# The opening of a two-layer transformer kernel: its first jobs dealt anew on all engines

## The diff under test

No instruction's work changes; orders do. On TensorE the scores of slot 1 come ahead of V of job 1, slots 2 and 3 come together ahead of the bias row, and the first projection of job 2 moves from behind slot 4 to ahead of it; V of job 2 gets PSUM bank 2. On VectorE the second net's modulation is ahead of a `qk_lower`, and the low halves of job 1 and their cosines move later among the maxima; `qk_lower(2, 1)` leaves slot 6 for the end of the second step, and in the third step the cosine, the low halves, and the sums of job 4 each move a slot or so. On ScalarE the high halves of the gate weights leave the opening for slots 2 and 3 of the second step. On GpSimd one rope sum goes ahead of `add_row(0)`. On the sync queue the three weight loads (1 MB for `stage[1]` and `stage[2]`, 256 KB for `w1_out`) go later.

```diff
--- before.py
+++ after.py
@@ -228,6 +228,8 @@
         def bank_number(j, name):
 
             if name == "out" and j == JOBS - 2:
+                return 2
+            if name == "V" and j == OPENED - 1:
                 return 2
             if name == "q1" and j < OPENED:
                 return 1
@@ -693,22 +695,22 @@
             net_out(1)
             project_qk(1, 0)
             project_qk(1, 1)
+            pe.wait_ge(mods1, 2)
             scores(0, 0)
+            scores(0, 1)
             project_v(1)
-            pe.wait_ge(mods1, 2)
-            scores(0, 1)
             scores(0, 2)
+            scores(0, 3)
             pe.wait_ge(w1_in[3], 16)
             pe.wait_ge(mods, 1)
             bias_row(1, [w1_out[:, k, :] for k in range(KT)])
-            scores(0, 3)
+            project_qk(2, 0)
             pe.wait_ge(row_taken, 2)
             for k in range(4):
                 last = turn(o_bank[0:B, k * P:(k + 1) * P], mod[:, 4 + k // 2, k % 2, :])
             last.then_inc(gs_turned, 1)
             scores(0, 4)
             max_turn(0, 0)
-            project_qk(2, 0)
             scores(0, 5)
             project_qk(2, 1)
             scores(0, 6)
@@ -1049,8 +1051,7 @@
                         times_cos(2, 1)
                     if sl == 5:
                         low_half(1, 1)
-                    if sl == 6:
-                        qk_lower(2, 1)
+                qk_lower(2, 1)
 
             def third_step():
                 for sl in range(SLOTS):
@@ -1059,14 +1060,14 @@
                         times_cos(3, 0)
                     if sl == 1:
                         norm_o(0)
-                    if sl == 3:
+                    if sl == 2:
+                        times_cos(3, 1)
+                    if sl == 4:
                         qk_lower(3, 0)
-                        times_cos(3, 1)
                         attn_low(0)
-                    if sl == 4:
+                    if sl == 5:
                         sumsA(4)
                         moments(4, 0, n.msA, True)
-                    if sl == 5:
                         qk_lower(3, 1)
                         dve.wait_ge(gs_stored, 16)
                         add_res(0)
@@ -1244,24 +1245,24 @@
             qk_lower(0, 0)
             times_cos(0, 1)
             gain_and_shift()
+            net_mods(1)
             qk_lower(0, 1)
-            net_mods(1)
             maxima(0, 0)
             maxima(0, 1)
+            norm_lowA(2)
             maxima(0, 2)
             times_cos(1, 0)
             take_row(1)
             maxima(0, 3)
-            norm_lowA(2)
             maxima(0, 4)
-            qk_lower(1, 0)
-            maxima(0, 5)
+            times_cos(1, 1)
             dve.wait_ge(gs_turned, 1)
             V.tensor_copy(gs_part[0:B, :, :], o_bank[0:B, :].rearrange("b (t n) -> b t n", t=TT)).then_inc(gs_copied, 1)
-            times_cos(1, 1)
+            maxima(0, 5)
+            qk_lower(1, 0)
             maxima(0, 6)
+            maxima(0, 7)
             qk_lower(1, 1)
-            maxima(0, 7)
             sumsA(3)
             moments(3, 0, n.msA, True)
             second_step()
@@ -1451,6 +1452,9 @@
                         norm_highA(3)
                     if sl == 2:
                         qk_higher(2, 0)
+                        high_half(1, 0)
+                    if sl == 3:
+                        high_half(1, 1)
                     if sl == 4:
                         take_m(1, 0)
                         qk_bias(3, 0)
@@ -1605,7 +1609,6 @@
             qk_bias(0, 1)
             take_v(0)
             norm_highA(1)
-            high_half(1, 0)
             qk_higher(0, 0)
             build_stack_upper(0, 0)
             affineA(2)
@@ -1615,7 +1618,6 @@
             qk_bias(1, 1)
             take_v(1)
             norm_highA(2)
-            high_half(1, 1)
             qk_higher(1, 0)
             take_m(0, 0)
             build_stack_upper(1, 0)
@@ -1742,9 +1744,9 @@
             rope_sum(2, 0)
             rope_sum(2, 1)
             rope_sum(3, 0)
+            rope_sum(3, 1)
             pool.wait_ge(row_taken, 2)
             add_row(0)
-            rope_sum(3, 1)
             rootA(4)
             rootB(0)
             add_row(1)
@@ -1908,20 +1910,17 @@
             for r in range(STACKS):
                 ones_rows(r, ones_in)
             load_x(2)
-            sp.dma_start(stage[1], w_all[1]).then_inc(staged[1], 16)
-            sp.dma_start(w1_out[:, :, :], columns(w_all[4], 768, 1024)).then_inc(w1_in[3], 16)
             swap(0, 0)
             swap(0, 1)
             build_stack(0, 0)
+            sp.dma_start(w1_out[:, :, :], columns(w_all[4], 768, 1024)).then_inc(w1_in[3], 16)
             swap(1, 0)
             build_stack(0, 1)
             swap(1, 1)
             load_x(3)
-            sp.wait_ge(split_l[0], 2)
-            sp.wait_ge(row_made, 1)
-            sp.dma_start(stage[2], w_all[2]).then_inc(staged[2], 16)
+            max_rows(0, 0)
             build_stack(1, 0)
-            max_rows(0, 0)
+            sp.dma_start(stage[1], w_all[1]).then_inc(staged[1], 16)
             swap(2, 0)
             build_stack(1, 1)
             max_rows(0, 1)
@@ -1930,6 +1929,9 @@
             sp.dma_start(gs_rows, gs_part[0:B, :, :].rearrange("b t n -> b (t n)")).then_inc(gs_stored, 16)
             build_stack(2, 0)
             max_rows(1, 0)
+            sp.wait_ge(split_l[0], 2)
+            sp.wait_ge(row_made, 1)
+            sp.dma_start(stage[2], w_all[2]).then_inc(staged[2], 16)
             swap(3, 0)
             build_stack(2, 1)
             swap(3, 1)
```

## The program it belongs to

```python
# layer 0, for each batch element
nx = x * rsqrt(mean(x*x) + EPS) * weight * (1 + scale) + shift   # scale, shift: a small net on cond
q, k, v = nx @ wq + bq, nx @ wk + bk, nx @ wv + bv
q = q * cos + rotate_half(q) * sin;  k = k * cos + rotate_half(k) * sin
attn = softmax(q k^T / sqrt(16)) v
x = x + attn @ wo + bo
nx = norm again, with a second small net
x = x + gelu(nx @ w_gate) * (nx @ w_up) @ w_down
# layer 1: layer norm scaled by cond, one attention (no rope), projection, residual, layer norm, residual
```

## Baseline

| | before |
|---|---|
| time, median of 3 | 1810.34 us (1810.18 to 1810.74) |
| profiled execution, its own time | 1810.98 us |
| its span | 1809.2 us |
| granted TensorE clock, mean | 0.99 |
| TensorE busy | 1768.7 us (98%) |
| VectorE busy | 1392.8 us (77%) |
| ScalarE busy | 1325.7 us (73%) |
| GpSimd busy | 442.3 us (24%) |
| TensorE's share of the chain that ended last | 93% |

### Its profile

One profiled execution on the slowest core, in us unless ns is written; L12 is line 12 of the kernel. 1 busy time (PEld: TensorE's weight loads), 2 busy tenths in 40 slices (PEclk: granted clock), 3 DMA queues, 4 the chain that ended last, 5 costly groups with the idle time before them and its releaser, 6 DMA issues.

```text
span 1809.2 us, 45206 instructions
## 1 busy us (share of the span) xinstructions
PE 1768.7 (98%) x17232; PEld 1456.3 (80%) x17232; DVE 1392.8 (77%) x2534; ACT 1325.7 (73%) x2126; POOL 442.3 (24%) x386
## 2 busy tenths in 40 slices
PE   7799999999999999999999999999999999999997
PEld 6578888888888888888888888888777777777774
DVE  6877777777777777777777777666888888888887
ACT  3576777677777777777777777766878787888875
POOL 1313232323232323322332322101111111111112
PEclk9899999999999999999999999999999999999999
DMA  6422222222232222222322223122445554545452
GB/s 182 147 91 86 92 82 92 91 94 86 88 99 85 91 89 96 80 94 87 97 79 93 90 94 106 66 90 97 136 144 146 143 148 144 151 138 157 136 154 83
DMA packets 133591, 196.59 MB, mean 109 GB/s; under 512 B 21569, under 2 KB 57953, under 8 KB 132994
## 3 DMA queue, kind: packets, MB, share of 16 engines
q1 hardware_dynamic: 131858, 191.73, 35.0%
q10 hardware_dynamic: 1520, 1.97, 0.4%
HBM read 49.86 MB, written 25.23 MB: 42 GB/s over the span
## 4 chain that ended last, share of the span: by engine, by line
PE 93%; DVE 3%; issue 1%; DMA 1%; ACT 1%; SPq 0%; ACTq 0%; POOL 0%; DVEq 0%; POOLq 0%
PE d_banks L291 20%; PE d_banks L292 16%; PE d_banks L293 16%; PE o_bank L377 13%; PE s_pair L345 12%; PE d_banks L297 9%; PE t_pair L366 6%; DVE mx L792 1%; DMA x_in<-in_x 0%; DMA qk_sw<-qk 0%; DVE atl L958 0%; ACTq L1312 0%; DVE qk_hl L993 0%; SPq L1793 0%; ACT probs L1331 0%
## 5 line engine op out<-in xcount | busy, mean ns | idle before, releaser
L792 DVE TENSOR_REDUCE mx<-s_pair 128x4 f32<-128x1024 f32 x508 | 621.2, 1223 | 206.0 <-PE s_pair L345 201.9
L1331 ACT ACTIVATE probs<-t_pair 128x1024 f32<-128x1024 f32 x508 | 522.0, 1028 | 260.7 <-PE t_pair L366 254.5
L291 PE MATMUL d_banks<-nbh,wh 128*128 128x256 f32 x1024 | 298.9, 292 | 0.8 <-DVE qk_hl L993 0.7
L292 PE MATMUL d_banks<-nbh,wl 128*128 128x256 f32 x1024 | 287.9, 281 | 0.0
L293 PE MATMUL d_banks<-nbl,wh 128*128 128x256 f32 x1024 | 286.9, 280 | 0.0
L377 PE MATMUL o_bank<-probs,val 128*17 128x256 f32 x4096 | 273.4, 385 | 0.1
L345 PE MATMUL s_pair<-stack 48*128 48x256 f32 x2032 | 257.4, 332 | 13.0 <-DVE mx L792 11.4
L345 PEld LDWEIGHTS s_pair<-stack 48*128 48x128 f32 x2032 | 152.4, 186 | 91.2 <-issue 32.5
L291 PEld LDWEIGHTS d_banks<-nbh,wh 128*128 128x128 f32 x1024 | 192.6, 188 | 32.9 <-issue 28.7
L366 PE MATMUL t_pair<-stack 49*128 49x256 f32 x2032 | 204.2, 279 | 0.8 <-ACT probs L1331 0.6
L292 PEld LDWEIGHTS d_banks<-nbh,wl 128*128 128x128 f32 x1024 | 192.7, 188 | 0.0
(11 more groups left out here) (157 smaller groups left out, 3757.0 us busy)
## 6 DMA issues: line engine op xcount, KB each, us to landing
stack<-qk_hl SPq DMA_DIRECT2D x753, 128.0 KB, 2.8
qk_sw<-qk SPq DMA_DIRECT2D x256, 64.0 KB, 2.0
x_in<-in_x SPq DMA_DIRECT2D x32, 256.0 KB, 3.2
x_res<-in_x SPq DMA_DIRECT2D x32, 256.0 KB, 2.6
mid<-x_rowed SPq DMA_DIRECT2D x32, 256.0 KB, 2.4
mid_n<-x_nrm SPq DMA_DIRECT2D x32, 256.0 KB, 3.2
x_in<-mid_n SPq DMA_DIRECT2D x32, 256.0 KB, 5.7
x_res<-mid SPq DMA_DIRECT2D x32, 256.0 KB, 5.1
```

Source lines behind the costliest of these rows:

```text
L291: mm(o, ah, bh, start=start and k == 0, stop=False, skip_group_check=True)
L292: mm(o, al, bh, start=False, stop=False, skip_group_check=True)
L792: V.tensor_reduce(mx[:, half, :, s::HALF].rearrange("p q c -> p c q"), pair[:, :, :].rearrange("p c (q k) -> p c q k", q=TT), AX_X, ALU.ma ...
L1331: A(probs[:, g % 2, :, h:h + 2, :].rearrange("p k j q -> p j k q"), pair[:, :, :].rearrange("p c (k q) -> p c k q", k=TT), ACT.Exp, scale= ...
```

## Measured

The kernel needs nearly the same time, 0.24% more.

| | before | changed |
|---|---|---|
| median of 22 runs each | 1811.15 us | 1815.42 us |
| ratio, 95% interval | | 1.0024 (1.0018 to 1.0030) |
| profiled execution, its own time | 1810.98 us | 1816.66 us |
| its span | 1809.2 us | 1814.9 us |
| granted clock, mean | 0.99 | 0.988 |

The kernel is slower by 0.24%, some 4.3 us. The two profiled executions lie 5.7 us apart, so the traces show somewhat more than the medians; they are used for where the time went. The next table is read from the timelines of the two profiled executions: each number is the start of the score matmuls of one slot.

The account below looks back on a forecast made before the run. From 105 us TensorE, never idle at full clock, bounds the kernel; before that VectorE's maxima and what stands between them set the slots. 3.65 + 1.6 - 0.9 - 0.5 gives about 3.9 us saved: 1806.5 us, range 1802.8 to 1811.0.

Parts of the forecast that it names:

- The end moves with the opening: From 105 us TensorE has no idle time and the full clock, so the end moves by as much as the opening shortens.
- VectorE's three idle times, 3.65 us: VectorE idles 0.76 us ahead of slot 1's maxima, 1.91 ahead of slot 5, 0.98 ahead of a low half; mostly removed.
- Job 1's stack lands at about 56 us: Ahead of the second step: job 1's low halves come later, so its stack lands at about 56 us.
- strongest way to a slower kernel: 1 MB loads ahead of job 2 and 3 swaps delay cosines and maxima some 2 us per step; 1814 us; slower 0.14.
- The sum: Gains 3.65 and 1.6 us, less 0.9 and 0.5 us, taken over the opening: about 3.9 us faster.
- the second step can start only some 1 us earlier: With job 1's stack late, the second step's start moves some 1 us earlier, not 3.4 us.
- 3.65 - 0.9 - 0.5: VectorE idle removed, less job 2's low half waiting for ScalarE, less 0.5 us for job 1's late stack.
- The low half of job 2's norm waits for ScalarE, 0.9 us: On VectorE this low half stands ahead of slot 2 and must wait for ScalarE, an estimated loss of 0.9 us.
- The late steps give back 1.6 of the 3.4 us: TensorE's two waits for maxima in later steps shrink; 1.6 us counted, as job 0's output projection then waits for its low half.
- The 2.21 us wait at slot 5 of the third step: TensorE waits 2.21 us there for maxima queued behind low halves and cosines, which move behind the maxima.
- The 1.18 us at the end of the second step: TensorE waits 1.18 us there for maxima queued behind low halves and cosines, which move behind the maxima.
- The gain of about 4 us: The forecast saving for the whole kernel, about 3.9 us, with faster by over 0.2% given 0.52.

## Review

### Why the prediction was wrong

A step is the eight slots of scores of one job, and its stack is the tile of query and key halves that these scores read; DMA pieces fill it once VectorE has made the low halves. The main cause of the measured slowdown is that job 1's stack, which the second step's first scores read, lands too late: at 60.35 us, after TensorE had waited 7.68 us. That is 3.8 of the 5.9 us by which the fifth step began later. Two parts of the change meet in it. The 1 MB load of the gate weights is issued within 0.3 us of the stack's last piece, which then takes 6.77 us to land; with that load alone back in its early place it took 3.71 us, the second step began at 56.1 us instead of 60.6 us, and the kernel took 1812.98 us, 2.5 us above the kernel before beside it, where the changed kernel lies 4.3 us above. In all six kernels with the new order on VectorE the piece took 6.50 to 7.66 us with the load late and 3.71 to 3.77 us with it early. And VectorE makes the low half that the transfers wait for at 51.54 us instead of 47.57 us; with that alone put back the second step began at 58.2 us and the kernel took 1813.42 us, 2.9 us above the kernel before, which is not clear of the noise of the totals. The second part of the loss, at the end of the second step and in the third, comes from another low half that was moved and from VectorE's later work there; it is taken up below. Point by point:

- **The end moves with the opening, since TensorE has no gap afterwards: right.** From 112 us to 1000 us it was busy 887.87 us of 888, and the 5.9 us by which the fifth step began later are the 5.7 us by which the span grew, within 0.2 us.
- **VectorE's three idle times, 3.65 us, mostly go: right in mechanism, worth nothing.** The 0.76 and 1.91 us went; the third (0.98 us, now 1.15 us) moved behind the maxima. The last maxima of the first step ended at 54.5 instead of 56.65 us. But what released the second step was no longer VectorE.
- **Job 1's stack lands at about 56 us: this is the step that failed.** It was worked out from the later low half, with the transfers at their old length. They met the 1 MB load and took 3.1 us more; with the load early the stack did land at 55.9 us. The prediction had the loads as its strongest way to a slower kernel, at 1814 us, but through swaps issued behind them, as two waits of 2 us. Such a wait came once, 1.62 us in the third step; the larger loss came from transfers issued just ahead of the load and from another queue, which it left out. It gave a slower kernel a chance of 0.14.
- **The sum does not follow its own limit.** It says that the second step can start only some 1 us earlier, and then counts 3.65 - 0.9 - 0.5 = 2.25 us for the opening. With 1 us it would have come to 2.6 us in all, not 3.9, still on the wrong side.
- **The low half of job 2's norm waits for ScalarE, 0.9 us: right in mechanism.** VectorE waited 1.69 us in the changed kernel and 0.64 to 1.88 us in the five others with its order, so the estimate lies within what the executions show.
- **The late steps give back 1.6 of the 3.4 us: wrong.** The 2.21 us wait at slot 5 of the third step did go. The 1.18 us at the end of the second step did not (again 1.18 us): the maxima of slot 7 start as soon as their scores are there, and the wait is those maxima's own length, 1.23 us, not the low half ahead of them. What it freed was lost behind it. The way from slot 6 to slot 7 of the third step grew from 3.8 to 5.4 us: VectorE has the sums of job 4, moved one slot later, ahead of the normalised input that TensorE waits for there, 2.62 us instead of 1.42. TensorE's clock was lower there as well, 0.71 instead of 0.78 from slot 5 of the third step to slot 1 of the fourth, and the transposes ahead of slot 7 took 1.12 us instead of 0.66. No run put the sums back alone, so the two are read from the traces and not separated. And moving job 2's low half behind slot 7 made ScalarE's next bias wait 1.95 us for it, with the exponentials behind the bias; TensorE waited 1.95 us for these. With the early load in place, putting this low half back as well brought the fifth step from 136.7 to 134.6 us, the 134.5 us of before.
- **Not seen at all: the 256 KB load of the next layer's output weights.** Moved beside job 0's stack, it goes with first scores at 38.7 us instead of 37.5 us; with all loads back they came at 37.9 us, with the 1 MB load alone back at 38.8 us. It was not put back alone.

The losses do not add. With the low half of job 2 alone put back, its wait vanished but VectorE stood 3.36 us at a late swap instead, and the time stayed at 1815.23 us. With the late loads put into the kernel before, the second step hid nearly all of it (57.2 against 56.8 us), since there the stack had slack, and the third step paid instead: 1814.59 us. There the swap came late and TensorE's clock was lower too, 0.67 instead of 0.86 from 76 to 112 us, and the run does not separate the two. The order on VectorE that was to save time is what used up the stack's slack. The full change costs 5.9 us in its trace; the early load and the early low half of job 2 together take it back to 0.1 us. The gain of about 4 us is in no run: no kernel reached the fifth step earlier than 134.6 us. With both put back slot 5 of the third step did begin 2.3 us earlier than before, at 88.2 us, but the way from there to slot 1 of the fourth step took 17.6 us instead of 15.4 us, with TensorE waiting 2.64 us for the normalised input and at a clock of 0.71.

### What to carry to other kernels

When the engine that sets the pace is relieved, look up what the next step reads and when it lands: a gain ends at the next wait, and the slack that hid a transfer is spent by the same move. A large load that nobody waits for soon belongs where no small transfer with a waiting reader is in flight, and in this kernel that held also for transfers issued just before it and from another queue; check its place on the DMA timeline, not only its place in one queue's program. Moving a small step behind a big one on one engine moves everything that stands behind its reader in another engine's program, so follow each moved step to what it releases. And when a change is worth a few parts in a thousand, compare marks inside the trace, with a repeat to show how far a mark moves by itself: here two executions of the same opening differed by up to 0.9 us.

### What the runs showed of the hardware

A 1 MB load and the 128 KB stack transfers stretched each other: the load of the gate weights landed in 5.0 us in its early place in the kernel before, and in 8.8 us beside the stack and the swaps; the last stack piece took 6.50, 6.77 and 7.66 us beside it and 3.71, 3.74 and 3.77 us without. Not every overlap costs as much: in the kernel before, the other 1 MB load was issued at 44.60 us and landed in 5.3 us, and the three stack pieces that the sync queue issued from 46.65 us on took 3.8 us in the median. The Trainium skill, "DMA: Bandwidth & Descriptors", section "Queues, rings and completion order", says that each DMA engine goes round between the queues that have work, a packet at a time. The piece that was issued 0.4 us ahead of the load and still took 7.66 us fits that; which packet ran when, no run here shows.

The longer gap did not cost clock in the step behind it. From the start of the second step to that of the third the mean granted clock was 0.74 in the kernel before, behind a gap of 2.51 us, and 0.75 in the changed kernel, behind 7.68 us:

```profile
56.80:76.50 19.70, 17.03 (x142) 11.61 (x143) 17.47 (x25) 13.18 (x22) 5.76 (x5) 0.74 0.34 104
60.60:79.80 19.20, 16.82 (x143) 11.57 (x143) 15.59 (x18) 13.67 (x21) 5.09 (x4) 0.75 0.54 153
```

In both, the first 5 us were granted 0.50 (1.2 GHz); the third 5 us were granted 0.97 and 1.00, all or nearly all at 2.4 GHz. The step took 19.7 and 19.2 us.
